# Two of four batch rows routed from the residual sums, with the other two turned back for the expert inputs

## The edit

For rows 2 and 3 the sums themselves are turned and multiplied by router weights that were scaled by the row's modulation and centred over the 256 inputs; the logits are then multiplied by 1/std per token, and a constant per expert (shift times Wr) is added. The normalization of these rows still runs on ScalarE, and its result goes to GpSimd, which makes their expert inputs: row 2 once the choice for row 1 is made, row 3 once the gates are transposed. Rows 0 and 1 are turned back by TensorE, four pieces before the search and four in its first rounds. Small products of the weights (router_sums, centre_router) are new. VectorE makes the choice for row 1 ahead of the residual of row 3, and that residual is added in two halves. The table of digits that the search reads is copied to PSUM.

```diff
+        logit_base = region(KK0 + 2752, 16).rearrange("p (b e) -> p b e", e=E)
+        std_late, shift_late = (region(KK0 + 2768 + 16 * i, 16).rearrange("p (b t) -> p b t", t=TB) for i in range(2))
+        one_column = region(KK0 + 2800, 1)
+        digit_ps = ps[:, 3, 256:256 + RADIX * (ROUNDS + 1)].bitcast(I32)
...
                     sp.wait_ge(attn_psum, B)
                     sp.dma_start(table, K["table"]).then_inc(table_in, 16)
                 sp.wait_ge(gate_ready, b + 1)
-                if b < ROWS_BY_POOL:
-                    sp.wait_ge(h2_by_pool, b + 1)
+                if b < TURNED:
+                    sp.wait_ge(h2_ready, 4 * b + 4)
                 else:
-                    sp.wait_ge(h2_ready, 4 * (b - ROWS_BY_POOL) + 4)
+                    sp.wait_ge(h2_by_pool, b - TURNED + 1)
                 sp.dma_start(row_tiles[b, :, :, D:ROW], tile_view[:, :, b, 2 * D:WIDE]).then_inc(rows_out, 16)
...
 
             def h2_rows(b):
 
-                pool.wait_ge(norm2_ready, 2 * b + 2)
-                pool.wait_ge(h2T_psum, 4 * b + 4)
+                pool.wait_ge(late_rows, b - TURNED + 1)
                 for t in range(0, TB, 2):
...
                 last.then_inc(h2_by_pool, 1)
 
             pool.wait_ge(mod_d_in, 16 * B)
-            for b in range(ROWS_BY_POOL):
-                h2_rows(b)
+            pool.wait_ge(gate_ready, TURNED)
+            h2_rows(B - 2)
+            pool.wait_ge(gateT_psum, 1)
+            h2_rows(B - 1)
+            pool.wait_ge(h2_psum, 4 * TURNED)
             weights_low(0, range(PIECES))
             pool.wait_ge(gates_out, 16 * B)
...
                     spec_out(unit + 4)
 
 
+            act.wait_ge(consts_in, 16 * 7)
+            act.wait_ge(modT_ready, 4)
+            for b in range(TURNED, B):
+                for dc in range(DC):
+                    nc.scalar.activation(wr_mod[:, b - TURNED, dc], wr_sb[:, dc], ACT.Copy, scale=modT[:, 3, dc, b:b + 1])
+            nc.scalar.activation(one_column, eps[:], ACT.Copy, scale=0.0, bias=1.0).then_inc(wr_ready, 1)
+
             with act.Fori(0, HEADS // 2) as hh:
                 for s in range(2):
...
@@ -767,13 +783,30 @@
                     nc.scalar.activation(h2T[b][:, dc, half * BANK:(half + 1) * BANK], ps[:, 2 + g % 2], ACT.Identity,
                                          scale=modT[:, 3, dc, b:b + 1], bias=modT[:, 1, dc, b:b + 1]).then_inc(h2T_ready, 1)
 
+            def late_std(b):
+                act.wait_ge(var2_ready, b + 1)
+                nc.scalar.activation(std_late[:, b - TURNED], mean_var[:, :, 1], ACT.Sqrt, bias=eps[:]).then_inc(std2_ready, 1)
+
+            def late_normal(b):
+                act.wait_ge(shift_ready, b + 1)
+                for t in range(TB):
+                    last = nc.scalar.activation(tile_view[:, t, b, 2 * D:3 * D], tile_view[:, t, b, D:2 * D], ACT.Identity,
+                                                scale=std_late[:, b - TURNED, t:t + 1], bias=shift_late[:, b - TURNED, t:t + 1])
+                last.then_inc(late_rows, 1)
+
+            def x2_turned(b, pieces):
+                for g in pieces:
+                    half, dc = g // 2, g % 2
+                    act.wait_ge(h2T_psum, 4 * b + g + 1)
+                    copy(h2T[b][:, dc, half * BANK:(half + 1) * BANK], ps[:, 2 + g % 2]).then_inc(h2T_ready, 1)
+
             def exponentials(b):
                 act.wait_ge(centred, b + 1)
                 of_row = [v.rearrange("p (t b) e -> p t b e", b=B)[:, :, b] for v in (probs, logits)]
                 nc.scalar.activation(*of_row, ACT.Exp).then_inc(exp_done, 1)
 
...
             normalize(0)
-            for b in range(B):
-                h2_turned(b)
-                if b + 2 < B:
-                    y_turned(b + 2)
-                if b + 1 < B:
-                    normalize(b + 1)
-                if b + 2 < B:
-                    exponentials(b)
+            h2_turned(0)
+            y_turned(2)
+            normalize(1)
+            exponentials(0)
+            h2_turned(1)
+            y_turned(3)
+            late_std(2)
+            late_normal(2)
+            exponentials(1)
+            x2_turned(2, range(4))
+            late_std(3)
+            x2_turned(3, (0, 1))
+            exponentials(2)
+            x2_turned(3, (2, 3))
+            late_normal(3)
+            exponentials(3)
+            for n in range(4):
+                h2_rows(n)
...
                         last = nc.scalar.activation(ps[:, (2, 4, 5)[i], 0:256], ps[:, 0, 0:256], ACT.Sign, scale=-1.0,
                                                     bias=cand[:, d:d + 1].bitcast(F32), accum_out=signs[:, d:d + 1])
                 last.then_inc(signs_ready, 1)
+                if n < 4:
+                    h2_rows(4 + n)
                 if n < PIECES:
-                    h2_rows(n)
                     weights_high(0, 0, (n,))
-            act.wait_ge(h2_by_pool, ROWS_BY_POOL)
+            act.wait_ge(h2_by_pool, B - TURNED)
             for k, width in enumerate((BLOCKS, REST)):
...
                 dve.wait_ge(attn_psum, b + 1)
                 dve.wait_ge(x_ready, b + 1)
                 att = ps[:, 4:8].rearrange("p a n -> p (a n)").rearrange("p (t d) -> p t d", t=TB)
-                tt(rows_of(b, D, 2 * D), att, x_again[b % 2], ALU.add).then_inc(x2_ready, 1)
+                if b < TURNED:
+                    tt(rows_of(b, D, 2 * D), att, x_again[b % 2], ALU.add).then_inc(x2_ready, 1)
+                else:
+                    first, rest = slice(0, TB // 2), slice(TB // 2, TB)
+                    tt(tile_view[:, first, b, D:2 * D], att[:, first], x_again[b % 2][:, first], ALU.add).then_inc(x2_half, 1)
+                    tt(tile_view[:, rest, b, D:2 * D], att[:, rest], x_again[b % 2][:, rest], ALU.add).then_inc(x2_ready, 1)
+                    dve.wait_ge(x2_half, b - TURNED + 1)
                 dve.wait_ge(x2_ready, b + 1)
-                if b >= 1:
+                if 1 <= b < TURNED:
                     dve.wait_ge(norm2_ready, 2 * b)
                 for t in range(TB):
...
                     last = nc.vector.bn_aggr(mean_var[:, t, :], stats[:, t, :])
                 last.then_inc(var2_ready, 1)
                 dve.wait_ge(std2_ready, b + 1)
-                link(nc.vector.reciprocal(std[:], std[:]))
+                scale, offset = (std[:], shift[:]) if b < TURNED else (std_late[:, b - TURNED], shift_late[:, b - TURNED])
+                link(nc.vector.reciprocal(scale, scale))
                 dve.wait_ge(var2_ready, b + 1)
-                nc.vector.scalar_tensor_tensor(shift[:], mean_var[:, :, 0], -1.0, std[:], ALU.mult, ALU.mult).then_inc(shift_ready, 1)
+                nc.vector.scalar_tensor_tensor(offset, mean_var[:, :, 0], -1.0, scale, ALU.mult, ALU.mult).then_inc(shift_ready, 1)
                 dve.wait_ge(shift_ready, b + 1)
...
 
                 row, greatest = of_row(logits, b), of_row(row_max, b)
                 dve.wait_ge(logit_psum, b + 1)
-                nc.vector.tensor_copy(row, ps[:, LOGIT_BANK[b], 0:TB * E].rearrange("p (t e) -> p t e", t=TB)).then_inc(logit_ready, 1)
-                dve.wait_ge(logit_ready, b + 1)
+                raw = ps[:, LOGIT_BANK[b], 0:TB * E].rearrange("p (t e) -> p t e", t=TB)
+                if b < TURNED:
+                    nc.vector.tensor_copy(row, raw).then_inc(logit_ready, 1)
+                    dve.wait_ge(logit_ready, b + 1)
+                else:
+                    tt(row, raw, std_late[:, b - TURNED].unsqueeze(2).to_broadcast(ROUTES), ALU.mult).then_inc(logit_ready, 1)
+                    dve.wait_ge(logit_ready, b + 1)
+                    link(tt(row, row, logit_base[:, b - TURNED].unsqueeze(1).to_broadcast(ROUTES), ALU.add))
                 link(nc.vector.tensor_reduce(greatest, row, AX.X, ALU.max))
                 tt(row, row, greatest.unsqueeze(2).to_broadcast(ROUTES), ALU.subtract).then_inc(centred, 1)
...
                     last = tt(gate_cols[:, r, :, b].rearrange("p e q -> p q e"), gate[:, r::2], mark[:, r::2], ALU.add)
                 last.then_inc(gate_ready, 1)
 
+            def centre_router():
+
+                dve.wait_ge(centre_psum, 1)
+                sums = ps[:, 3, 0:16].rearrange("p (b e) -> p b e", e=E)
+                for dc in range(DC):
+                    nc.vector.scalar_tensor_tensor(wr_centred[:, :, dc], sums, -1.0 / D, wr_mod[:, :, dc], ALU.mult, ALU.add)
+                nc.vector.tensor_copy(logit_base, ps[:, 3, 16:32].rearrange("p (b e) -> p b e", e=E)).then_inc(centre_ready, 1)
+                dve.wait_ge(centre_ready, 1)
+
             add_bias(0)
             add_bias(1)
+            centre_router()
             residual(0)
             residual(1)
-            for b in range(B):
-                if b == B - 1:
-                    choose_experts(b - 1)
-                if b + 2 < B:
-                    add_bias(b + 2)
-                centre_logits(b)
-                if b + 2 < B:
-                    residual(b + 2)
```

(91 more changed lines are left out.)

## The program it belongs to

```python
x = u                                                  # 4 rows of 1024 tokens, 256 wide
h = layernorm(x) * (1 + ca) + sa
x = x + ga * attention(h)                              # heads of long convolutions, then Wo and bo
h2 = layernorm(x) * (1 + cb) + sb
probs = softmax(h2 @ Wr)                               # 8 experts
topk_probs, topk_experts = top_k(probs, 2)
for e in range(8):
    g_masked = where(e among the token's two experts, its probability, -inf)
    vals, idx = top_k(g_masked, 1280)                  # over the 4096 tokens
    y[idx] += vals * (relu(h2[idx] @ W1[e]) @ W2[e])
x = x + gb * y
```

## Where the time went without the edit

| | us |
|---|---|
| median of 3 runs | 1184.23 |
| lowest, highest | 1183.21, 1185.89 |
| the profiled execution's own time | 1188.42 |
| span of its trace | 1185.9 |
| PE, DVE, ACT, POOL busy | 1115.9, 806.5, 430.6, 571.7 |

### Its profile

One profiled execution on the slowest core, in us unless ns is written; L12 is line 12 of the kernel. 1 busy time (PEld: TensorE's weight loads), 2 busy tenths in 40 slices (PEclk: granted clock), 3 DMA queues, 4 the chain that ended last, 5 costly groups with the idle time before them and its releaser, 6 DMA issues.

```text
span 1185.9 us, 16918 instructions
## 1 busy us (share of the span) xinstructions
PE 1115.9 (94%) x5771; PEld 968.2 (82%) x5771; DVE 806.5 (68%) x1474; ACT 430.6 (36%) x818; POOL 571.7 (48%) x427
## 2 busy tenths in 40 slices
PE   8999999999999999999995469999999999999996
PEld 5877888888888888887884358989898989999896
DVE  5578999589999999999567865444444444444443
ACT  5321222333233333332555512534444444444332
POOL 3201000377777777774340232666575657575722
PEclk9999999999999999999885558999999999999999
DMA  7110022442011110102432232653535444433322
GB/s 272 36 36 12 14 51 45 143 122 90 25 31 33 33 33 33 33 22 72 142 125 96 74 90 44 192 128 80 135 88 129 97 118 103 111 54 80 65 33 27
DMA packets 73841, 93.37 MB, mean 79 GB/s; under 512 B 5780, under 2 KB 61844, under 8 KB 73800
## 3 DMA queue, kind: packets, MB, share of 16 engines
q1 hardware_dynamic: 55784, 60.97, 16.6%
q0 software_dynamic: 18016, 31.86, 13.8%
HBM read 65.31 MB, written 23.31 MB: 75 GB/s over the span
## 4 chain that ended last, share of the span: by engine, by line
PE 76%; issue 12%; DVE 5%; ACT 3%; POOL 2%; DMA 1%; SPq 0%; DVEq 0%; POOLq 0%; ACTq 0%
PE ps L1518 28%; PE ps L1673 19%; PE ps L1689 12%; PE ps L1690 6%; PE ps L1429 3%; PE ps L1546 2%; PE ps L1652 2%; DVE arena_rounded L864 1%; ACT ps L810 1%; POOL hT_low L577 1%; PE ps L1569 1%; ACT qkv L759 1%; DMA arena<-in_w_qkv 1%; PE ps L1394 1%; PE ps L1450 1%
## 5 line engine op out<-in xcount | busy, mean ns | idle before, releaser
L1673 PE MATMUL ps<-arena_rounded,w_high 128*128 128x384 f32 (+1 forms) x768 | 212.3, 357 | 2.1 <-DVE arena_rounded L864 2.1
L591 POOL TENSOR_TENSOR kv_low<-arena,kv_high 128x512 fp32r<-128x512 f32 x128 | 185.7, 1481 | 41.2 <-ACT kv_high L657 41.2
L1518 PE MATMUL ps<-kv_high,toep_high 128*128 128x512 f32 (+1 forms) x512 | 193.1, 377 | 1.1 <-POOL kv_low L591 1.1
L1518 PE MATMUL ps<-kv_low,toep_high 128*128 128x512 f32 (+1 forms) x512 | 193.2, 377 | 0.0
L1518 PE MATMUL ps<-kv_high,toep_low 128*128 128x512 f32 (+1 forms) x512 | 192.4, 376 | 0.0
L1332 DVE SCALAR_TENSOR_TENSOR hidden_low<-ps,hidden_high 128x384 fp32r<-128x384 f32 (+1 forms) x192 | 115.6, 602 | 101.4 <-ACT hidden_high L833 101.1
L615 POOL DMA_INDIRECT out<-arena x80 | 126.2, 1578 | 107.3 <-DVE arena L864 99.9
L1673 PEld LDWEIGHTS ps<-arena_rounded,w_high 128*128 128x128 f32 x768 | 141.5, 191 | 13.3 <-issue 2.5
L833 ACT ACTIVATE hidden_high<-ps 128x384 fp32r<-128x384 f32 (+1 forms) x192 | 101.3, 528 | 128.1 <-PE ps L1673 128.1
L864 DVE TENSOR_TENSOR arena<-qkv 128x512 f32 (+1 forms) x128 | 133.4, 1099 | 5.9 <-DMA qkv<-arena 5.7
L1673 PE MATMUL ps<-arena_rounded,w_low 128*128 128x384 f32 (+1 forms) x384 | 137.3, 357 | 0.0
(11 more groups left out here) (213 smaller groups left out, 2023.5 us busy)
## 6 DMA issues: line engine op xcount, KB each, us to landing
arena<-ssm_scratch SPq DMA_DIRECT2D x32, 320.0 KB, 3.2
qkv<-in_w SPq DMA_DIRECT2D x16, 512.0 KB, 5.0
qkv<-in_w SPq DMA_DIRECT2D x8, 1024.0 KB, 8.9
arena<-in_u SPq DMA_DIRECT2D x7, 1024.0 KB, 6.3
row_scratch<-qkv SPq DMA_DIRECT2D x4, 1056.0 KB, 4.7
qkv<-arena SPq DMA_DIRECT2D x32, 128.0 KB, 2.4
row_scratch<-arena SPq DMA_DIRECT2D x4, 1024.0 KB, 6.4
out<-qkv SPq DMA_DIRECT2D x4, 1024.0 KB, 9.5
```

What stands on the lines that cost most here:

```text
L591: nc.gpsimd.tensor_tensor(kv_parts[s][1][:, quarter], kv_flat[s][:, quarter], kv_parts[s][0][:, quarter].bitcast(F32), ALU.subtract).then_ ...
L1518: last = mm(ps[:, 4 * s + g, (lo - 2 * g) * B * 64:BANK], toep_parts[s][a][:, o * P:(o + 1) * P], kv_parts[s][x][:, src], start=n == 0 and ...
L1673: last = mm(ps[:, f % 4, 0:width], w1_parts[q][a][:, dc * F + f * P:dc * F + (f + 1) * P], xeT_parts[x][dc][:, 0:width], start=dc == 0 and ...
```

## A guess before measuring

One chain, with no engine full, was taken to set the time between heads and experts. Gate transposes 4.0 us earlier, about 0.2 us lost to small products and weight preparation, search unchanged: 1180.4 us, range 1177.8 to 1183.8.

## Timing with the edit

New time over old: 1.0023, so close to no change.

The changed kernel took 1187.82 us (median of 17 runs, 1184.73 to 1189.17), the kernel before 1184.52 us (17 runs beside them, 1183.21 to 1187.50): a ratio of 1.0023, 95% interval 1.0016 to 1.0031. It is slower, by 2.7 us by the ratio and 3.3 us by the medians. The forecast was 1180.4 us, in a range of 1177.8 to 1183.8 us.

What follows compares the result with a forecast made beforehand.

Steps and rivals of the forecast that it cites:

- 4.0 us gained ahead of the gate transposes: Routing before the search: gates of row 3 transposed at 639.8 instead of 643.8, taken as the change in the time.
- 0.2 us lost to small products: On TensorE: the six small router products early and the preparation of weights cost about 0.2 us.
- the search behind it keeps its rounds: Search after the gate transposes: rounds unchanged, so the shift of that transpose counts as the whole change.
- The delay of row 3's residual: On VectorE before routing row 3: with choice 1 running until 619.7, residual 3 starts 1.9 us later than before.
- No engine is full: Between head stage and expert stage: no engine is full, and one chain sets the time.
- 4.04 us of normalization: ScalarE's normalization of row 3, 4.04 us, leaves the route, since turning and routing start from the sums.
- GpSimd's interference: Strongest way to slower: GpSimd slows VectorE's small operations in rounds and choice 2, giving 1186.8 us; slower had 0.08.
- six hits: Six slowdowns of VectorE by GpSimd, about 1.1 us each, in the rounds and choice 2, would eat the gain.
- centring of row 2: On the route before choice 2: centring, table load and exponential of row 2 end at 628.5.
- router 3: Router product of row 3: second half starts near 630, needs half of 6.83 us, ends at 633.8, with choice 2.

## Review

### Why the prediction was wrong

**The main cause.** The forecast was 1180.4 us: 4.0 us gained ahead of the gate transposes, 0.2 us lost to small products, nothing changed in the search. The kernel became slower because four rounds of the search went from 2.74 to 4.14 us, 5.6 us in all. In these rounds ScalarE copied out a piece of row 1 that TensorE turned only in the same round, behind the count. With the turns put one step ahead again, and nothing else, the rounds were 2.74 us and the kernel took 1181.14 us instead of 1187.82; with the late turn put alone into the kernel before, all eight of its turning rounds were 4.14 us and it took 1193.25 instead of 1184.44.

**The step that failed first: "the search behind it keeps its rounds".** The prediction took the shift of the gate transposes as the whole change. In a round of the kernel before, ScalarE is busy for nearly all of the 2.74 us: in the one that began at 658.86 it had done the thresholds, the copy and the rounding at 661.35, and began the next at 661.60. With 0.25 us to spare, any long wait of ScalarE's lengthens the round. The diff showed it: piece n+1 in round n became piece 4+n in round n, with four pieces ahead of the search, all of them already copied out by ScalarE. The prediction read that as work moved out of the rounds. Work had gone: in four of eight rounds there is none of it. But what counts is the distance between producer and consumer, and that had fallen from one round to none.

**Why a wait of 1.7 us costs 1.4 us a round.** In a round of the changed kernel ScalarE stood 1.65 us at the copy; in the kernel before it stood 0.25 us at the end of the round, for the next candidate. ScalarE's timeline, first before, then changed:

```profile
661.60 0.45 ACT L810 ACTIVATE ps<-ps,cand 128x256 f32<-128x256 f32 x1 [0.25 <-DVE cand L1219]
```

```profile
648.26 0.60 ACT L666 ACTIVATE qkv<-ps 128x512 f32<-128x512 f32 x1 [1.65 <-PE ps L1678]
```

The new wait replaces the old one, and the difference, 1.40 us, is what the round grew by (2.74 to 4.14). The wait is that long because ScalarE works in program order. The rounding of weights behind the copy has its data and could have run, but it stood behind the wait. With it placed ahead of the copy, the round was 3.62 us, 0.52 less. The Trainium skill, in Perfetto Trace Analysis, section Tensor Engine Instruction (MATMUL, LD_WEIGHTS), says that ScalarE, VectorE and GpSimd take their execution queues strictly first in, first out; the trace agrees, in the 0.52 us.

**The second step that failed: 4.0 us gained before the gate transposes.** By the two first traces it looks nearly right (643.79 to 639.62). It is not. In a second trace of the kernel before, the stage from the end of the heads to the gate transposes took 82.19 us and not 85.04; in the changed kernel it took 82.03. So the difference is 0.2 us as these two traces came. They are not alike, though. The router product of row 0 and the projection of row 2 behind it, on TensorE and the same in both kernels, took 12.3 us in the second trace before (583.84 to 596.2) at a mean granted clock of 0.86, and 14.0 us in the changed kernel (583.94 to 597.9) at 0.76. In one trace of the new order they too took 12.3 us (the run in which GpSimd began row 3 only after the fifth count, which changes nothing ahead of the transposes): there the stage took 80.34 us, 1.9 us less than 82.19. So like against like the gain is 1.9 us, about half of the 4.0, from one pair of traces. The first trace before also had 14.0 us there, and in the projection of row 3 a second loss (10.08 us against 8.84); the changed kernel's 82.03 us are 3.0 less than its 85.04, so that second loss is in this difference. Three of four traces of the new order had the 14.0 us and one of three of the old; whether the new order brings it on is not shown. What the prediction had wrong:

- The delay of row 3's residual was put at 1.9 us. Counted from the end of the heads it starts at 59.0 us in the first trace before (617.79 less 558.75), at 56.2 us in the second (614.02 less 557.83), at 60.6 us in the changed kernel (618.20 less 557.59) and at 58.9 us in the run with GpSimd later (617.37 less 558.45). Against the trace that the prediction read the delay is 1.6 us, near the forecast. Between the two traces with 12.3 us it is 2.7 us: the choice for row 1, now ahead of the residual on VectorE, ends long after the projection of row 3.
- The trace that the prediction read was a slow one as a base. "No engine is full" was said of the whole stretch, but TensorE was busy for all 11.00 us from 607 to 618 us in it, at a granted clock of 0.70, and the residual of row 3 waited for that work.
- The 4.04 us of normalization did leave the route of row 3, but the delay eats much of it. Its router product starts 69.3 us after the heads in the second trace before (627.12), 67.5 in the run with GpSimd later (625.91) and 69.1 in the changed kernel (626.73), and from there to the gate transposes all need 12.9 us.

**What held.** GpSimd next to the rounds cost nothing: with the digit table in PSUM, VectorE's OR of it with the candidates stayed at 0.22 us while GpSimd ran, and with the turns a step ahead the rounds kept 2.74 us beside GpSimd. That the move to PSUM was needed for this is not shown: no run left the table in SBUF beside GpSimd's row. The prediction named GpSimd's interference as the strongest way to a slower kernel, at 1186.8 us (six hits of 1.1 us less the gain of 4.0; the 0.2 us of small products is left out of that sum, and four hits would already have eaten the gain). That this is near the 1187.82 that was measured is luck: with GpSimd kept out of the first rounds they stayed at 4.14 us. The small router products, put at 0.2 us with the preparation of the weights, cost 0.4 us on TensorE: from the second turn of row 0 to its projection it is 2.16 us (559.46 to 561.62) instead of 1.80 (560.62 to 562.42). Interference did hit the centring of row 2 (a subtract and an add took 0.93 and 1.11 us instead of 0.23), but router 3 was the later of the two and hid it.

**What stays open.** The search (5.6 us more) and the routing (0.2 less) explain 5.4 us; the changed kernel's trace and the second trace before differ by 5.3 (spans 1186.5 and 1181.2), the medians by 3.3. The execution traced of the changed kernel lies 1.0 us above its median, that of the second trace 0.9 below. The kernel with the turns ahead is 3.3 us faster than the kernel before by the medians, but its trace has only 0.3 us of that in routing and search and 2.0 us in the expert stage, whose code is the same. There the granted clock from 20 to 40 us after the first product was 0.83 in both traces of the kernel before and 1.00 in this one. In the other traces it was 0.83 too where the stage took 481.47 and 482.21 us, and 0.91 where it took 479.04. The eight executions of the kernel with the turns ahead part by the clock as well. Five with a mean granted clock of 0.959 to 0.962 took 1180.06 to 1181.47 us; three with 0.955 or 0.956 took 1182.97 to 1184.52, where most executions of the kernel before lie (median 1184.44, clock 0.952 to 0.958). So it is not shown that the kernel with the turns ahead is faster by its own order, beyond about 1 us. Of the 6.7 us between it and the changed kernel the traces tie the 5.7 us of the search to the turns. Why the clock was higher was not tried.

### What to carry to other kernels

When work is moved between rounds of a loop that hangs on two engines, count for each piece how many rounds lie between the engine that makes it and the one that takes it; here four rounds with work and a distance of none cost 5.6 us more than eight rounds with work and a distance of one. Before a gain is read as a difference from a stage of one trace, compare the profiled execution's own time with the median: here it lay 3.9 us above (1188.42 against 1184.52), and 2.9 us of it were in the very stage from which the gain was taken. On an engine with little to spare in a round, put what is ready ahead of what has to be waited for.

### What the runs showed of the hardware

The same code met different granted clocks of TensorE at the same place. Kernel before, first trace, columns: stretch, us, busy of PE, PEld, DVE, ACT, POOL, granted clock, DMA share, GB/s:

```profile
584.00:590.00 6.00, 6.00 (x40) 5.93 (x39) 4.25 (x14) 5.17 (x12) 5.92 (x4) 0.69 0.96 307
...
607.00:618.00 11.00, 11.00 (x40) 9.29 (x41) 9.37 (x43) 5.58 (x10) 5.05 (x5) 0.70 0.80 258
```

and the second trace of the kernel before:

```profile
584.00:588.00 4.00, 4.00 (x36) 3.90 (x35) 3.53 (x13) 3.42 (x9) 3.92 (x3) 0.97 1.00 323
...
604.00:614.00 10.00, 9.89 (x43) 8.17 (x43) 9.52 (x42) 5.33 (x9) 5.51 (x5) 0.83 0.90 300
```

TensorE was busy for nearly all of these stretches in both; a mean of 0.70 is a mixture of its two levels, 1.2 and 2.4 GHz. Over the seven traces the expert stage, whose code is the same, took 479.04 to 482.35 us.

GpSimd's instructions stretched VectorE's with two inputs in SBUF, by up to 1.1 us, a little less than the length of one of GpSimd's (1.2 to 1.3 us). With GpSimd's row put off, its subtractions ran beside the end of the search, and there a maximum of one element went from 0.16 to 1.26 us and a scan from 0.67 to 1.69. The OR with one input in PSUM stayed at 0.22 beside GpSimd's multiplies and adds. The Trainium skill states this in SBUF — State Buffer, section Who interferes with whom: a VectorE instruction with two SBUF inputs contends with a GpSimd instruction that reads SBUF. The trace agrees.
